# Weight load in two parts behind the averaging pack, and a new order of the opening products, in a two-layer attention kernel on eight cores

**Profile.** The page is one execution under the profiler, slowest core; times in us unless marked ns, Lnnn a source line. Parts: engine busy times, 40 slices in busy tenths (PEclk is TensorE's granted clock), DMA queues, the critical chain, the costliest instruction groups (busy, mean ns, idle before and its releaser), DMA issues.

```text
span 59.5 us, 1225 instructions; the slowest of 8 cores (56.9 to 59.5 us)
## 1 busy us (share of the span) xinstructions
PE 53.2 (89%) x478; PEld 40.3 (68%) x478; DVE 37.6 (63%) x104; ACT 30.8 (52%) x60; POOL 5.2 (9%) x14
## 2 busy tenths in 40 slices
PE   2994199999989999999999999999999999999820
PEld 1772166988876767888976788877665776877600
DVE  0078016127999989569545996697897974256730
ACT  2540016334538712791796471795359686787100
POOL 4892513000000000000000000000000000000000
PEclk9999955557999999999999999999999999999996
DMA  0411800000000000000000000000000000001111
GB/s 0 118 59 26 156 25 1 0 0 0 0 0 0 11 0 0 0 0 0 6 0 0 0 11 0 6 0 0 11 0 0 0 0 0 0 0 33 22 22 22
DMA packets 1202, 0.79 MB, mean 13 GB/s; under 512 B 651, under 2 KB 1163, under 8 KB 1196
## 3 DMA queue, kind: packets, MB, share of 16 engines
q1 hardware_dynamic: 1196, 0.70, 5.3%
HBM read 0.57 MB, written 0.13 MB: 12 GB/s over the span
## 4 chain that ended last, share of the span: by engine, by line
PE 81%; DMA 8%; DVE 5%; issue 1%; ACT 0%; DVEq 0%
PE o_ps L348 30%; PE pair_a L348 15%; PE pair_b L348 13%; PE pair_c L348 13%; PE t_ps L348 10%; DMA pack_w<-pack_w_in 4%; DMA xq<-xq_in 4%; DVE neg_max L348 2%; DVE pack_w L348 1%; DVE bn_parts L348 1%; ACT o_sb L348 0%; DVE out_sb L348 0%; DVE rec L348 0%; DVEq L166 0%; DVE moments L348 0%
## 5 line engine op out<-in xcount | busy, mean ns | idle before, releaser
L348 PE MATMUL o_ps<-probs,val 128*64 128x128 f32 x128 | 8.8, 279 | 0.0
L348 PE MATMUL o_ps<-probs,xv 128*64 128x128 f32 x128 | 8.3, 278 | 0.0
L348 PEld LDWEIGHTS o_ps<-probs,xv 128*64 128x64 f32 x128 | 6.8, 136 | 1.8 <-issue 1.5
L348 ACT ACTIVATE probs<-pair_c 128x1024 f32<-128x1024 f32 x7 | 7.2, 1024 | 1.3 <-PE pair_c L348 1.1
L348 PEld LDWEIGHTS o_ps<-probs,val 128*64 128x64 f32 x128 | 6.8, 136 | 1.4 <-issue 1.0
L348 DVE TENSOR_REDUCE neg_max<-pair_b 128x1 fp32r<-128x1024 f32 (+1 forms) x6 | 7.3, 1221 | 0.6 <-PE pair_b L348 0.6
L348 PE MATMUL o_ps<-const-bfloat16-1.0 128*128 128x256 bf16 x32 | 6.5, 350 | 1.1 <-PEq L938 1.1
L348 ACT COPY o_sb<-o_ps 128x128 f32<-128x128 f32 x11 | 2.9, 265 | 8.8 <-PE o_ps L348 8.8
L348 ACT ACTIVATE probs<-pair_a 128x1024 f32<-128x1024 f32 x6 | 6.1, 1024 | 1.3 <-PE pair_a L348 1.2
L348 PEld LDWEIGHTS o_ps<-const-bfloat16-1.0 128*128 128x128 bf16 x32 | 3.8, 126 | 2.5 <-issue 1.3
L348 DVE TENSOR_REDUCE neg_max<-pair_a 128x1 fp32r<-128x1024 f32 (+1 forms) x4 | 4.9, 1217 | 0.2 <-PE pair_a L348 0.2
(11 more groups left out here) (124 smaller groups left out, 93.8 us busy)
## 6 DMA issues: line engine op xcount, KB each, us to landing
pack_a<-pack_a_in SPq DMA_DIRECT2D x1, 129.0 KB, 2.2
xq<-xq_in SPq DMA_DIRECT2D x1, 128.0 KB, 2.2
out<-out_sb SPq DMA_DIRECT2D x4, 32.0 KB, 1.5
pack_t<-pack_t_in SPq DMA_DIRECT2D x1, 123.5 KB, 3.8
pack_w<-pack_w_in SPq DMA_DIRECT2D x1, 114.1 KB
ident<-ident_in SPq DMA_DIRECT2D x1, 64.0 KB, 2.2
```

The lines of the kernel that those rows point to most:

```text
L348: made = operation(*operands, **options)
```

**Timings so far.**

| what | value |
|---|---|
| time, median of 3 runs | 61.23 us |
| time of the profiled execution | 61.06 us |
| its span on the slowest core (core 2) | 59.5 us |
| spans of cores 0 to 3 | 59.4, 59.3, 59.5, 59.4 us |
| spans of cores 4 to 7 | 56.9, 57.8, 58.2, 58.1 us |
| PE, DVE, ACT, POOL busy on core 2 | 53.2, 37.6, 30.8, 5.2 us |

**Computes.**

```python
h = group_norm(x, gamma, beta)                 # 8 groups
q, k, v = h @ wq + bq, h @ wk + bk, h @ wv + bv
attn = softmax((q @ k.T) * 32 ** -0.5)         # 1024 x 1024
x = h + (attn @ v) @ wp + bp                   # layer 0
q, k, v = x @ Wf + bf, x @ Wg + bg, x @ Wh + bh
x = gamma * (softmax(q @ k.T) @ v) + x         # layer 1
```

**Change tried.**

`wz` becomes VectorE's first step. `pack_w` is loaded in two parts with a semaphore each: the first 416 columns (`lq3`, `lq`, `rk`, `lv`, `rp`) and the other 469 (`pr`, `t1`, `gd`, `beta`, `gamma1`). On TensorE the four spreads of x come ahead of H and P, each into a bank of its own; G1 and G0 come ahead of W; G3 comes behind the first scores. The zero products are dealt out anew. Copies of R0 and R2 change between ScalarE and VectorE, and two memsets of GpSimd move behind `turn`.

```diff
+W_FIRST = W_COLS["pr"].start
 PE_PLAN = (
-    "Z20:O N:A0 H:A1 R0:B0 R1:B1 R2:C0 P:T R3:A0 Z3:O W:T Z1:O G1:A1 G3:A0 G0:C1 S0.1:B G2:C0 S0.0:A G4:C1 S2.1:B "
-    "V1:T M0:A0 V0:O X0.1:A S1.1:B X0.0:C Z1:O S1.0:A O0.1:O S2.0:B M1:T S3.0:C O0.0:O M2:T X1.1:A X1.0:B S3.1:C "
-    "T0:T O1.1:O O1.0:O X2.1:A K0:B T1:T X2.0:C M3:A0 O2.1:O ...
+    "Z21:O N:A0 Z1:O R0:B0 R1:B1 R2:C0 R3:C1 H:A1 Z1:O P:T G1:A0 G0:C0 W:T Z1:O S0.1:B G3:C1 Z1:O S0.0:A G2:C0 "
+    "G4:C1 S2.1:B V1:T M0:A0 V0:O X0.1:A S1.1:B X0.0:C S1.0:A O0.1:O S2.0:B M1:T S3.0:C O0.0:O M2:T X1.1:A X1.0:B "
+    "S3.1:C T0:T O1.1:O O1.0:O X2.1:A K0:B T1:T X2.0:C M3:A0 Z1:O O2.1:O ...
 ACT_ORDER = (
-    "h i r1 t p r3 r2 w g1 g3 g0 g2 g4 m0 v0 ...
+    "h i r0 r1 t r3 p g1 g0 w g3 g2 g4 m0 v0 ...
 DVE_ORDER = (
-    "bn wz ag msq lo sq ve nm r0 G t0 uh ul wl l1 l3 l0 s0.1 s0.0 l2 s2.1 l4 v1 ...
+    "wz bn ag msq lo sq ve nm r2 G uh ul t0 l1 l0 wl s0.1 l3 s0.0 l2 s2.1 l4 v1 ...
 POOL_ORDER = (
-    "ones one half tok tok1 one1 pad1 rstd pr turn "
+    "ones one half tok tok1 rstd pr turn one1 pad1 "
...
             sp.wait_ge(dve_done, dve_at("wz"))
-            sp.dma_start(pack_w[0:W_ROWS, :], w_in).then_inc(w_loaded, 16)
+            sp.dma_start(pack_w[0:W_ROWS, 0:W_FIRST], w_in[:, 0:W_FIRST]).then_inc(w_loaded, 16)
+            sp.dma_start(pack_w[0:W_ROWS, W_FIRST:W_WIDTH], w_in[:, W_FIRST:W_WIDTH]).then_inc(v_loaded, 16)
             sp.dma_start(ident[:, :], i_in).then_inc(i_loaded, 16)
             sp.dma_start(pack_t[:, :], t_in).then_inc(t_loaded, 16)
...
-                    q.wait_ge(w_loaded, 16)
+                    q.wait_ge(v_loaded, 16)
...
```

More of the change, by code:

```diff
@@ L120 @@
 PE_PLAN = (
[6 rows of a table removed]
[6 rows of a table added]
 ).split()
 ACT_ORDER = (
-    "h i r1 t p r3 r2 w g1 g3 g0 g2 g4 m0 v0 x0.1 x0.0 m1 o0 m2 x1.1 x1.0 o1 x2.1 k0 x2.0 m3 k1 x3.0 o2 x3.1 o3 "
+    "h i r0 r1 t r3 p g1 g0 w g3 g2 g4 m0 v0 x0.1 x0.0 m1 o0 m2 x1.1 x1.0 o1 x2.1 k0 x2.0 m3 k1 x3.0 o2 x3.1 o3 "
     "m4 k2 m5 x4.0 x5.0 k3 o4 m6 o5 a8 m8 x6.0 x8.0 m7 a7 o6 x7.0 m9 a9 o8 x9.0 m10 o7 x10.1 o9 x10.0 o10 "
@@ L217, in attention_layers @@
         w_loaded = sem("w_loaded")
+        v_loaded = sem("v_loaded")
         t_loaded = sem("t_loaded")
```

**Estimate beforehand.** The prediction took the serial chain up to the first maxima on the slowest core as the bound where the change acts: 61.2 - 1.7 - 2.55 = 57.0 us, taken as 57.3 us for a core that may drop, range 56.2 to 59.4 us.

**After the run.** The kernel now needs 5.6% less time.

The changed kernel takes 57.76 us (median of 4 runs, 57.73 to 57.77) against 61.16 us before (61.02 to 61.29): a ratio of 0.944, with a 95% interval of 0.942 to 0.947, or 3.40 us. The span of the slowest core falls from 59.5 to 56.2 us.

What follows compares the result with a forecast made beforehand.

Steps and rivals of the forecast that it cites:

- The weight load leaves the path: Opening chain: zeros and weight-load issue move forward by over 2 us, so the first weight product no longer waits for it.
- The averages stay where they are: Opening chain: the product of the averages stays at 5.33 us on core 4, behind the zero products.
- The copy of P: Opening chain, after averages, spreads and H: the copy ends near 7.9 us instead of 8.93 us, a gain of 1.0 us.
- G1 (the first of the queries) at once behind it: Behind the copy of P: G1 follows at once, no longer behind W and zero products, a gain of 0.6 us.
- So 1.7 us at equal clock: Chain up to the first maxima: 1.0 us, 0.6 us and 0.1 us together gain 1.7 us at equal clock.
- G3 (queries of a further 256 pixels): Ahead of the first scores: G3 leaves their way, a gain of 0.1 us.
- the forecast of 1.6 us: Chain up to the first maxima without G3's 0.1 us: the 1.0 us at P's copy and 0.6 us at G1.
- The clock term of 2.55 us: TensorE after its idle stretch: core 2's low clock made its first maxima 2.55 us later than core 4's; this is regained.
- Filling the idle stretch with spreads should keep the higher level: TensorE's idle stretch ahead of the first weight product: spreads there keep the higher clock on most cores; 59.5 us otherwise.
- The way to a slower kernel: Opening loads: three at once delay x and averaging pack by 1 us or more, clock falls, 61.9 us; slower: chance 0.03.
- The allowance from 57.0 to 57.3 us: Slowest of eight cores: one may still drop in clock for part of the stretch, so 57.3 us instead of 57.0 us.

**Why the prediction was right, and where a term and a reason were off.**

The main cause of the 3.40 us is that TensorE no longer idles for the weights ahead of the first weight product (H). The larger part of it is not the idle time but the clock. Before the change TensorE idled until 6.9 to 7.2 us, for 1.15 to 1.84 us, and seven of the eight cores then ran at its lower level (1.2 GHz) for 3 to 7 us; on the slowest, the first maxima (the row maxima of the first scores) started 2.55 us later than on the one core that ran at 2.4 GHz from there on. With eight zero products in the idle stretch and nothing else changed, the kernel took 58.66 us against 61.07 us: 2.41 us without any work moved. The Trainium skill, in "TensorE: Matmul & The Clock Gate" (section "HAM oscillation — how this bites in real kernels"), tells of a kernel whose waits for loads, of some 3 to 5 us between bursts of products, throw the array back to its slow clock. This trace agrees in kind, with 0.53 granted from 7.5 to 14.5 us on the slowest core before and 1.00 after, but here waits of 1.84 us and less were enough.

Point by point:

- The weight load leaves the path. This held: the product that waited 1.15 to 1.84 us for it shows no wait for a load on any core after.
- The averages stay where they are, behind the zero products. This held: 5.33 us before, 5.53 us after, with one zero product more.
- The copy of P (the second product of weights) was to end 1.0 us earlier, at 7.9 us. It ended at 8.25 us, 0.68 us earlier than the 8.93 us on the core at the higher clock before. Of what is missing 0.2 us are the averages; the rest is the way from there, with spreads at 0.53 us a pair against 0.36 us, as the slowest core was still at the lower level, and with two zero products in between.
- G1 (the first of the queries) at once behind it, 0.6 us. This held at G1: from the end of that copy to G1 it was 0.64 us before and 0.05 us after. But half of it did not reach the scores, as W (the value weights) and its zero product, which used to stand ahead of G1, now stand between the queries and the first scores, where they take 0.29 us.
- "So 1.7 us at equal clock", read at the first maxima, is the term that was mis-sized: it measured 0.85 us where it counts. The first maxima did gain 1.49 us at equal clock (11.95 to 10.46 us), but the sum carried this to the end of the kernel, and the third maxima gained only 0.85 us (14.85 to 14.00 us). G3 (queries of a further 256 pixels), priced at 0.1 us for leaving the way of the first scores, gave 0.50 us at the first maxima and took it back: its correction had moved from ahead of the first maxima to between the first and the second, whose distance grew from 1.14 to 1.77 us. With G3 back in its old place all three maxima came 0.99 us earlier than before the change, and the kernel took 57.64 us, the same as with the change. So without G3 too the forecast of 1.6 us was 0.6 us too high, by the two points above.
- The clock term of 2.55 us held in size: the eight zero products alone brought 2.41 us, and by the spans of the slowest core and of the one at the higher clock it is 2.6 us.
- "Filling the idle stretch with spreads should keep the higher level" gives the right effect to the wrong part. With the new orders but the old load, four of five executions still had three or four cores at a lower mean clock, and took 59.0 to 60.5 us; the one without them took 58.06 us. With the new load but the old orders the kernel took 57.57 us (median of four), and without the one execution of 59.97 us it is at a ratio of 0.942 (0.938 to 0.946) against 0.944 (0.942 to 0.947) for the whole change. The early load is sufficient for the gain, and the new orders add nothing to it.
- The way to a slower kernel, with x and the averaging pack held up by a third load (61.9 us, for which no sum was given), did not come up on the path. x still arrived at 3.1 to 3.4 us. The averaging pack came at 4.8 us or later on three cores of eight, on the slowest at 5.2 us, against one core of eight before, but its product started behind the zero products anyway.

The allowance from 57.0 to 57.3 us for a core that drops for a part of the stretch was spent on the wrong thing: no core dropped, and the time of 57.76 us comes from the mis-sized term. So that the time lies within 0.5 us of the forecast is in part luck.

With the weights in one load instead of two the changed kernel took 57.76 us, the same: issued early, either form lands before the slowest core needs it. The Trainium skill, in "Perfetto Trace Analysis" (section "DMA Optimizations"), says that splitting a load may let the overall task complete sooner where the DMA engines are otherwise idle. The runs agree only where the load is late. With the new orders and the zeros in their old place, the weights in two parts gave 57.74 to 58.74 us and a first weight product at 6.48 to 6.88 us; in one part they gave 58.06 to 60.45 us and 6.83 to 7.22 us.

What stays open is whether the new orders make the clock safer once the load is early. With the early load alone one core had a span of 58.4 us in one of four executions (59.97 us). That is as long as on cores that ran slow before the change, but its recorded clock was 0.997, and no row shows what held it. In the twelve executions of the whole change and of its two variants with an early load (G3 back, one load) this did not occur, which is too few to tell.

**What to carry to other kernels.**

Work that needs nothing, such as zeros under a load, belongs ahead of what waits for data, when its engine is idle anyway; look for loads that are issued late only for such a reason. If TensorE idles ahead of a dense stretch, compare the same product on several cores: where it takes 0.75 us on one and 0.49 us on another, the idle time costs more in clock than in waiting, and a few zero products in the gap show within one run how much. Measure an expected gain at the last point where the old and the new order have done the same work (here the third maxima), not at the first milestone that moves.

**What the runs showed of the hardware that was not expected.**

The recorded clock can miss the lower level. Core 0 of the kernel before shows 1.00 for the whole stretch, here with its span of 59.4 us:

```profile
7.50:14.30 6.80, 6.80 (x34) 5.51 (x32) 2.66 (x9) 3.04 (x9) 0.60 (x1) 1.00 0.02 8
```

Its zero products, its first weight product and two later products, then those of core 2 (recorded near half) and of core 4 (recorded at full speed), each from the timeline of the kernel before:

```profile
1.10 4.43 PE L348 MATMUL o_ps<-const-bfloat16-1.0 128*128 128x256 bf16 x20 [1.10 <-PEq L938]
...
7.00 0.79 PE L348 MATMUL pair_a<-pack_w 128*128 128x128 f32 x2 [1.26 <-DMA pack_w<-pack_w_in]
...
11.08 0.64 PE L348 MATMUL pair_a<-pack_w 128*128 128x128 f32 x2
...
11.62 1.16 PE L348 MATMUL pair_a<-pack_w 128*128 128x256 f32 x2
```

```profile
1.10 3.69 PE L348 MATMUL o_ps<-const-bfloat16-1.0 128*128 128x256 bf16 x20 [1.10 <-PEq L938]
...
11.24 0.64 PE L348 MATMUL pair_a<-pack_w 128*128 128x128 f32 x2
...
11.78 1.16 PE L348 MATMUL pair_a<-pack_w 128*128 128x256 f32 x2
```

```profile
1.10 4.42 PE L348 MATMUL o_ps<-const-bfloat16-1.0 128*128 128x256 bf16 x20 [1.10 <-PEq L938]
...
9.57 0.39 PE L348 MATMUL pair_a<-pack_w 128*128 128x128 f32 x2
...
9.86 0.65 PE L348 MATMUL pair_a<-pack_w 128*128 128x256 f32 x2
```

By its durations core 0 was as slow as core 2. The Trainium skill, in "TensorE: Matmul & The Clock Gate" (section "Seeing it yourself"), says that the trace's clock events have been "observed to be unreliable"; this trace agrees, with a record of 1.00 beside products of 1.16 us that take 0.65 us on core 4.

Nor does every slow core show a fall. On core 2 the last of the twenty zero products ran at the higher level already (all twenty took 3.69 us against 4.43 us on core 0), and behind the idle stretch the clock was low: there it fell. On cores 0, 1 and 3 everything ran at the lower level up to the idle stretch and behind it; whether the clock rose and fell in between, or never rose, no row shows. Core 4 did the same work up to there, idled 1.38 us against 1.26 us on core 0, and came out at the higher level (0.49 us for the first weight product against 0.79 us). So the length of the idle time alone does not decide.

The cores fall into groups. In the profiled execution of the kernel before, the span was 56.9 us on core 4, 57.8 to 58.2 us on three cores that fell between 8.0 and 9.3 us, and 59.3 to 59.5 us on the four whose first weight product already ran slow (0.75 to 0.80 us).
